# Gate transposes ahead of the residual, gate loads on two queues, and the shift product between two tiles

### What is the reference?

```python
y = einsum('bpi,di->bpd', patches, W) + b
h = layernorm(y) * gamma + beta
# sigmoid attention, 8 heads, tokens of one clip
q, k, v = (layernorm(h) @ W).reshape(b, s, f, h)   # for Wq, Wk, Wv
h = h + relu((sigmoid(q k^T * 8) v) @ Wo)
# 16 experts, 2 of them weighted for each token
x = layernorm(h)
logits = x @ gate_w + gate_b
vals, idx = top_k(logits, 2);  w = softmax(vals)
e = relu(x @ w1[e] + b1[e]) @ w2[e] + b2[e]        # for all 16 e
h = h + layernorm(x + sum(w * e[idx])) * gamma + beta
```

### What does the change do?

The transposes of the first half's gates come ahead of the second half's residual product on TensorE, and VectorE, not ScalarE, copies them out of PSUM. Of the eight gate loads of the first half, the four of the second expert group are issued by ScalarE after it has moved the second half's features; all eight loads of the second half stay on SyncE. The second half's gate store is issued by ScalarE. At the start, one product of zeros stands behind the two weight products, and the shift product moves from ahead of the first embedding group to between its two tiles.

```diff
--- before.py
+++ after.py
@@ -128,12 +128,12 @@
             sem(n) for n in ("act_wf", "act_sq", "act_a", "act_m", "act_xff", "act_t", "act_sig",
                              "act_ysb", "act_oT", "act_xn2", "act_xs2", "act_share", "act_gT", "act_z", "act_root"))
         (dve_link, dve_scaled, dve_wf, dve_shift2, dve_shift, dve_y, dve_pad, dve_hc, dve_xd, dve_a, dve_m,
-         dve_xff, dve_t, dve_ysb, dve_oT, dve_h1b, dve_xn2, dve_gap, dve_gate, dve_lg, dve_part, dve_last, dve_var,
+         dve_xff, dve_t, dve_ysb, dve_oT, dve_h1b, dve_xn2, dve_gap, dve_gate, dve_gT, dve_lg, dve_part, dve_last, dve_var,
          dve_fin, dve_out, dve_roots) = (
              sem(n) for n in (
                  "dve_link", "dve_scaled", "dve_wf", "dve_shift2", "dve_shift", "dve_y", "dve_pad", "dve_hc",
                  "dve_xd", "dve_a", "dve_m", "dve_xff", "dve_t", "dve_ysb", "dve_oT", "dve_h1b", "dve_xn2", "dve_gap",
-                 "dve_gate", "dve_lg", "dve_part", "dve_last", "dve_var", "dve_fin", "dve_out", "dve_roots"))
+                 "dve_gate", "dve_gT", "dve_lg", "dve_part", "dve_last", "dve_var", "dve_fin", "dve_out", "dve_roots"))
         pool_idle, pool_half, pool_rstd, pool_acc = (
             sem(n) for n in ("pool_idle", "pool_half", "pool_rstd", "pool_acc"))
 
@@ -195,6 +195,12 @@
 
         out_rows = out.rearrange("b p d -> (b p) d").rearrange("(t p) d -> p t d", p=T)
 
+        def load_gates(engine, h, c, i):
+            ps = CHUNKS[c]
+            src = g_dram[h, i * EP + ps[0]:i * EP + ps[-1] + 1, :]
+            engine.dma_start(gbc[i * D:(i + 1) * D, h, ps[0]:ps[-1] + 1, :],
+                             src.unsqueeze(0).broadcast_to([D, len(ps), N])).then_inc(ld_g[h][c], 16)
+
         @block.sync
         def _(sp):
             sp.dma_start(norm[:, :], norm_in).then_inc(ld_norm, 16)
@@ -209,14 +215,14 @@
             sp.dma_start(w2_sb[:, :, :], w2_in).then_inc(ld_w2, 16)
 
             for h in range(HALVES):
-                sp.wait_ge(act_gT, h + 1)
-                sp.dma_start(g_dram[h], gT[:, h * N:(h + 1) * N]).then_inc(wr_g[h], 16)
+                if h == 0:
+                    sp.wait_ge(dve_gT, 1)
+                    sp.dma_start(g_dram[h], gT[:, h * N:(h + 1) * N]).then_inc(wr_g[h], 16)
                 sp.wait_ge(wr_g[h], 16)
-                for c, ps in enumerate(CHUNKS):
+                for c in range(len(CHUNKS)):
                     for i in range(2):
-                        src = g_dram[h, i * EP + ps[0]:i * EP + ps[-1] + 1, :]
-                        sp.dma_start(gbc[i * D:(i + 1) * D, h, ps[0]:ps[-1] + 1, :],
-                                     src.unsqueeze(0).broadcast_to([D, len(ps), N])).then_inc(ld_g[h][c], 16)
+                        if (h, i) != (0, 1):
+                            load_gates(sp, h, c, i)
 
             for n, ts in enumerate(FINAL[:-1]):
                 sp.wait_ge(dve_out, n + 1)
@@ -343,6 +349,8 @@
             def move_gT(h):
                 act.wait_ge(pe_gT, h + 1)
                 nc.scalar.copy(gT[:, h * N:(h + 1) * N], bank[SPARE][0:E, 0:N]).then_inc(act_gT, 1)
+                act.wait_ge(act_gT, 1)
+                act.dma_start(g_dram[h], gT[:, h * N:(h + 1) * N]).then_inc(wr_g[h], 16)
 
             def hidden(k):
                 h, p = STEPS[k]
@@ -389,11 +397,13 @@
             move_o(1)
             hidden(0)
             third_squares(1)
-            move_gT(0)
             hidden(1)
             third_norm(1)
             hidden(2)
             move_xs2(1)
+            act.wait_ge(wr_g[0], 16)
+            for c in range(len(CHUNKS)):
+                load_gates(act, 0, c, 1)
             gate_shares(1)
             hidden(3)
             hidden(4)
@@ -622,6 +632,8 @@
             gates_pick(0)
             gates_end(0)
             move_o(1)
+            dve.wait_ge(pe_gT, 1)
+            nc.vector.tensor_copy(gT[:, 0:N], bank[SPARE][0:E, 0:N]).then_inc(dve_gT, 1)
             third_moments(1)
             third_norm(1)
             third_residual(1)
@@ -662,15 +674,17 @@
                     mm(bank[bk][:, :], idle[:, :], idle[:, :].unsqueeze(1).broadcast_to([128, 4, 128]),
                        start=True, stop=True)
 
-            def embed(i):
+            def embed(i, js=(0, 1)):
                 n = min(i, len(LOADS) - 1)
                 pe.wait_ge(ld_x[n], 16)
-                for j, t in enumerate(GROUPS[i]):
+                for j in js:
+                    t = GROUPS[i][j]
                     for c in range(2):
                         at = X_AT[n] + (t - LOADS[n][0]) * ROW + c
                         last = mm(embedded(i)[:, j, :], xT[:, at:at + ROW], wf[:, c, :], start=(c == 0),
                                   stop=(c == 1))
-                last.then_inc(pe_y, 1)
+                if js[-1] == 1:
+                    last.then_inc(pe_y, 1)
 
             def fold_queries():
                 pe.wait_ge(ld_qk, 16)
@@ -832,11 +846,13 @@
                 r = slice(c * D, (c + 1) * D)
                 mm(bank[WF_BANK[c]][:, 0:WIDE], tokw[r, :], centre_scale[r, :], start=True,
                    stop=True).then_inc(pe_wf, 1)
+            keep_warm(1, 7)
+            pe.wait_ge(dve_wf, 1)
+            pe.wait_ge(act_wf, 1)
+            embed(0, (0,))
             mm(bank[SHIFT_BANK][:, 0:WIDE], tokb.broadcast_to([D, ROW]), centre_scale[0:D, :], start=True,
                stop=True).then_inc(pe_shift, 1)
-            pe.wait_ge(dve_wf, 1)
-            pe.wait_ge(act_wf, 1)
-            embed(0)
+            embed(0, (1,))
             embed(1)
             mm(bank[SHIFT2_BANK][:, 0:D + 1], tokbe.broadcast_to([D, ROW]), centre_mean, start=True,
                stop=True).then_inc(pe_shift2, 1)
@@ -896,12 +912,13 @@
             pe.wait_ge(ld_w1, 16)
             project(1)
             layer1(0)
+            gates_first(0)
             residual(1)
-            gates_first(0)
             layer1(1)
             layer1(2)
             pe.wait_ge(ld_w2, 16)
             layer2(0)
+            pe.wait_ge(dve_gT, 1)
             features_first2(1)
             layer1(3)
             gate_logits(1)
@@ -917,7 +934,7 @@
                 layer1(k)
                 layer1(k + 1)
                 if k == 10:
-                    pe.wait_ge(act_gT, 2)
+                    pe.wait_ge(act_gT, 1)
                     pe.wait_ge(pool_acc, pool_sums(EP - 1))
                     collect(0, acc[:, 0, :], first=True).then_inc(pe_fin, 1)
                 layer2(k - 1)
```

### What does the profiler show before the change?

One profiled execution on the slowest core, in us unless ns is written; L12 is line 12 of the kernel. 1 busy time (PEld: TensorE's weight loads), 2 busy tenths in 40 slices (PEclk: granted clock), 3 DMA queues, 4 the chain that ended last, 5 costly groups with the idle time before them and its releaser, 6 DMA issues.

```text
span 67.1 us, 1768 instructions
## 1 busy us (share of the span) xinstructions
PE 59.7 (89%) x648; PEld 33.3 (50%) x648; DVE 37.8 (56%) x137; ACT 38.3 (57%) x119; POOL 24.9 (37%) x31
## 2 busy tenths in 40 slices
PE   4989998989989989999999999999995999997800
PEld 1269985755658638956147243333325333334700
DVE  0233678872671449964423967009440999749670
ACT  0462596677361676129990886575759648480520
POOL 2000868360000140001400068936899197576000
PEclk9999999999999999999999999999999999999985
DMA  0999970000000000000015899801579860300011
GB/s 0 243 294 362 413 299 0 10 0 5 0 0 10 5 10 0 0 0 10 17 37 174 231 233 226 188 21 35 185 265 263 209 138 9 68 0 0 0 32 36
DMA packets 3971, 6.76 MB, mean 101 GB/s; under 512 B 1494, under 2 KB 2812, under 8 KB 3964
## 3 DMA queue, kind: packets, MB, share of 16 engines
q1 hardware_dynamic: 3148, 5.92, 31.8%
q10 hardware_dynamic: 816, 0.74, 3.6%
HBM read 6.37 MB, written 0.29 MB: 99 GB/s over the span
## 4 chain that ended last, share of the span: by engine, by line
PE 48%; POOL 18%; DVE 12%; ACT 8%; issue 7%; POOLq 2%; DVEq 0%
PE bank L798 12%; POOL acc L252 10%; PE bank L807 9%; POOL rstd L239 6%; PE bank L751 5%; PE bank L662 4%; ACT junk L269 3%; PE bank L781 3%; PE bank L759 2%; DVE part L541 2%; PE bank L773 2%; POOLq L44 2%; PE bank L765 2%; DVE ysb L481 2%; ACT twice L297 2%
## 5 line engine op out<-in xcount | busy, mean ns | idle before, releaser
L353 ACT ACTIVATE h1e<-bank,rows 128x448 f32<-128x448 f32 x32 | 17.9, 635 | 7.3 <-PE bank L798 7.3
L239 POOL TENSOR_TENSOR rstd<-var,mhalf 128x2 f32<-128x2 f32 (+1 forms) x11 | 8.7, 794 | 25.5 <-ACT junk L269 15.5
L252 POOL TENSOR_TENSOR acc<-acc,part 128x448 f32<-128x448 f32 x12 | 13.6, 1135 | 4.1 <-DVE part L541 3.0
L798 PE MATMUL bank<-xs,w_sb 64*128 64x448 f32 x64 | 14.6, 568 | 0.0
L807 PE MATMUL bank<-h1e,w_sb 128*64 128x448 f32 x60 | 13.0, 553 | 0.0
L541 DVE SCALAR_TENSOR_TENSOR part<-bank,rows,gbc 128x448 f32<-128x448 f32 (+1 forms) x15 | 9.2, 647 | 6.3 <-PE bank L807 5.4
L798 PEld LDWEIGHTS bank<-xs,w_sb 64*128 64x128 f32 x64 | 5.4, 185 | 7.4 <-issue 7.1
L807 PEld LDWEIGHTS bank<-h1e,w_sb 128*64 128x64 f32 x60 | 3.6, 135 | 6.8 <-ACT h1e L353 4.2
L248 POOL TENSOR_TENSOR acc<-acc,xs 64x448 f32<-64x448 f32 x2 | 2.3, 1128 | 6.5 <-DVE acc L541 6.5
L671 PE MATMUL bank<-wf,xT 128*128 128x130 f32 x32 | 4.1, 280 | 0.2 <-DVE wf L580 0.2
L671 PEld LDWEIGHTS bank<-wf,xT 128*128 128x128 f32 x32 | 3.7, 190 | 0.5 <-DVE wf L580 0.4
(11 more groups left out here) (96 smaller groups left out, 81.9 us busy)
## 6 DMA issues: line engine op xcount, KB each, us to landing
gbc<-gates_dram SPq DMA_DIRECT2D x4, 448.0 KB, 6.6
w_sb<-in_w_dram SPq DMA_DIRECT2D x2, 512.0 KB, 5.6
gbc<-gates_dram SPq DMA_DIRECT2D x8, 112.0 KB, 2.7
gbc<-gates_dram SPq DMA_DIRECT2D x4, 224.0 KB, 3.8
vo_w<-in_vo_dram SPq DMA_DIRECT2D x1, 384.0 KB, 4.9
xT<-in_x_dram SPq DMA_DIRECT2D x1, 260.0 KB, 4.1
qk_w<-in_qk_dram ACTq DMA_DIRECT2D x1, 256.0 KB, 4.3
const<-in_const_dram ACTq DMA_DIRECT2D x1, 218.0 KB, 4.3
```

The source lines that it names most:

```text
L239: nc.gpsimd.tensor_tensor(rstd[r, n, at], var[r, n, at], mhalf[r, at], ALU.pow).then_inc(pool_rstd, 1)
L252: nc.gpsimd.tensor_tensor(acc[:, h, :], acc[:, h, :], part[:, k % 3, :], ALU.add).then_inc(pool_acc, 1)
L353: nc.scalar.activation(h1e[:, k % 3, i, :], bank[Z_BANK[k % 2][i]][:, 0:N], ACT.Relu, bias=b12T[:, 2 * p + i:2 * p + i + 1]).then_inc(act_ ...
L798: mm(bank[Z_BANK[k % 2][i]][:, 0:N], w1_sb[r, p, :], xs2[r, h * N:(h + 1) * N], start=True, stop=True).then_inc(pe_z, 1)
```

### How long did it take before?

| what | value |
|---|---|
| time, median of 3 runs | 72.95 us (70.59 to 76.42) |
| the profiled execution's time | 68.94 us |
| its span | 67.1 us |
| mean granted TensorE clock | 0.984 |
| TensorE products busy | 59.7 us (89%) |
| ScalarE busy | 38.3 us (57%) |
| VectorE busy | 37.8 us (56%) |
| GpSimd busy | 24.9 us (37%) |
| gate loads of 112 KB, issue to landing | 2.7 us (median of 8) |
| gate loads of 224 KB | 3.8 us (median of 4) |
| gate loads of 448 KB | 6.6 us (median of 4) |
| gate stores of 28 KB | 2.7 us (median of 2) |

### Did it help?

Run time went up by 1.9%.

The changed kernel took 71.36 us (median of 6 runs, 70.32 to 73.23), the kernel before 69.94 us in its 6 runs of the same comparison (68.48 to 76.42). Disturbed runs are left out of every ratio of a kernel's time to the time before, while some of the profiles further on are of such runs and are read for their waits and stages alone. The ratio is 1.0189, with a 95% interval of 1.0138 to 1.0239. A second comparison gave 1.0268 (1.0086 to 1.0450). The change makes the kernel slower, by about 1.3 us, where 0.8% faster was forecast; whether it is more or less than 2% slower is not settled, since both intervals hold 2%.

The account below looks back on a forecast made before the run. TensorE runs almost without a gap from 29 to 50 us, then GpSimd's sums and the product waiting for them pace it. 0.86 - 0.25 - 0.05 gives about 0.55 us gained: 72.3 us predicted, range 69.8 to 74.4.

Parts of the forecast that it names:

- 0.86 us gained by earlier gates: Product waiting for GpSimd's sums: gates land sooner, sums end 1.5 us sooner, TensorE can use only 0.86 us.
- less 0.3 us: Costs set against the gain: 0.25 us for the shift product at the start, and a further 0.05 us.
- ScalarE's issues: Ahead of ScalarE's hidden layer: four gate loads take about 1.8 us to issue and fit its 1.94 us idle time.
- The strongest other way: Gate loads: queues delay each other, early chunks after 38.5 us, dense stretch 1.5 us longer, near 74.2 us; over 2% slower: 0.16.
- the forecast's middle band: Whole kernel: time within 2% of the kernel before, chance 0.58.
- The last chunk: VectorE's part at 45.19: 3.21 us idle read as the last gate load, about 45.1; two queues bring about 43.
- The sooner store: Gate store on SyncE: leaves at about 31.1 us instead of 32.04, with transposes ahead of the residual and VectorE copying.
- The start: First embedding group: the 0.38 us shift product, moved between two tiles on the path, loses 0.25 us.
- The product of zeros: Start of the kernel: the one product of zeros hides behind VectorE's copy.
- The second features: Second half: residual ends 0.4 us later, ScalarE saves 0.51 us of copying; features about level, 0.1 us at most.

### Why was the prediction wrong?

The forecast was 0.8% faster: 0.86 us gained by earlier gates, less 0.3 us. Measured was 1.9% slower. Its time of 72.3 us lay near the 71.36 us by luck: the three earlier runs of the kernel before had a median of 72.95 us, and six have 69.94. Its levels do not add up to the tenth either: 72.95 less 0.55 is 72.4 us and not 72.3, and 1.5 us more is 74.45 and not 74.2.

**The main cause: the second expert group's first gates land too late.** This is the step that failed: the forecast judged the two queues by the last load only. A step's multiplication needs the gates of both groups, and the very first step needs a load of 112 KB of each. Before, SyncE issued these two as its first and second. The change has SyncE issue all of the first group, and ScalarE the second group's first load 1.7 us after SyncE's start. Beside the first group's large chunks that load took 6.1 us to land, where 112 KB on SyncE's queue took 2.8 us. VectorE stood 1.96 us for it and TensorE 1.31 us behind VectorE, in the stretch where TensorE had had almost no gap. The gates part alone, with the old start, had a ratio of 1.0189 (1.0097 to 1.0282), as much as the whole change; in its profile TensorE stood 0.56 and 1.88 us for parts that lacked gates. With the same late order on a single queue the kernel had 1.0409 (1.0206 to 1.0611) and TensorE stood 2.84 us for the first gated part. With the second group's two small loads back on SyncE, and ScalarE still issuing the large ones, TensorE's waits for gated parts were gone, and the time from the second half's project products to the collecting product was 23.53 us, against 24.22 and 24.29 with the change and 23.75 before. That last kernel has no ratio, so that the recovery is shown in the profile and not in the time.

The other profile of the change, with a first store of 3.6 us instead of 1.5, has no such wait. There both queues began together, the second group's first load took 3.2 us, and 0.47 us were lost in another way: ScalarE's issues made its hidden layer 0.42 us late, and the last gates came no sooner, so that nothing was won.

**The strongest other way had the mechanism, at three times its size.** It said that the queues would hold each other up, that the early chunks would land after 38.5 us and that TensorE's dense stretch would grow by 1.5 us. The landing was at 41.35 us, and the stretch grew by 0.5 us in the profiles. The 1.9% lie in the forecast's middle band, within 2%, to which it gave 0.58; what the forecast had wrong is the sign. The late first gates could have been worked out before the run: the new issue order was in the diff, and a 448 KB load took 5.9 to 7.2 us.

**The last chunk: right in what waited, too much in what two queues give.** The forecast read the 3.21 us ahead of VectorE's fifth part as a gate load, although the profile names TensorE. In the profile before, the last 448 KB load landed 7.2 us after its issue, at 45.1 us, where the part starts; the forecast wanted it at about 43 us, 2.1 us sooner. Counted from the second half's project products, this part starts 1.0 us sooner in one profile of the change and 0.5 us later in the other.

**Right in size, but not kept: 0.86 us at the collecting product.** In the profile of the change with the fast store the wait for GpSimd at this product was gone, so the gain was made, and TensorE's 1.31 us for the first part took it back; in the other profile the wait was 0.90 us. With transposes first, VectorE's copy and all loads on SyncE the stretch took 22.84 us, 0.91 less than before, and the wait at the collecting product was gone. But with a first store of 3.2 us the same kernel took 24.88 us there, and in time its ratio is 0.9950 (0.9834 to 1.0067).

**The sooner store.** It was put at 31.1 us from a start level with before. It left at 31.99 and 32.11 us; less the 0.8 and 0.9 us that the start had lost, that is 31.2 us, 0.1 us from the forecast. What was not foreseen is the landing: the first store took 1.5 us in some profiles and 3.1 to 3.6 us in others, of kernels with the same store, and 2.5 us in one more. In one profile of the change this took back all of the head start.

**ScalarE's issues fit in one of the two profiles of the change.** They took 2.4 and 2.7 us, not 1.8. After a store of 1.5 us they begin early enough, and ScalarE's gap stays 1.95 us. After a store of 3.6 us they end late: the hidden layer starts 0.42 us later against the stream and TensorE waits 0.24 us for it.

**The start: 0.42 us where 0.25 us was put.** The shift product between the tiles is on the path with its full time from start to start, 0.42, 0.42 and 0.41 us in three profiles, and 0.73 us in a fourth whose products ran at a slower pace. With the start of the change alone the ratio is 1.0045 (0.9979 to 1.0110). The product of zeros did hide behind the copy: from VectorE's copy to the first embedding product it is 0.41 us with it and without it (4.45 to 4.86, and 4.14 to 4.55).

**The second features, 0.05 us late, were sized well:** from the project products to their transposes 6.51 us against 6.45.

**The division stays open.** How the 1.3 us divide between the parts is not known: the profiles put 0.8 to 0.9 us on the start and 0.5 on the gates, the ratios 0.3 and 1.3 us, so that the two ways of counting differ by 0.5 to 0.8 us for each part. The profile before had the fastest start of all the profiles here, which makes the first split too hard on the start. The ratios are not free of this pace either: with four small loads added on ScalarE, an execution of 71.10 us that the ratio includes had begun at half pace. The ratio of 1.0409 rests on two executions of that kernel.

### What carries over to other kernels?

When loads are split over two queues, split them by when they are needed, not by what they hold: every consumer waits for the slower of its two loads. Judge a reordering by the first wait and by the last, and ask at each what stands behind it; here VectorE's 2.46 us for a late chunk reached TensorE only as 0.64 us at the product that collects GpSimd's sums, and 1.96 us for the first chunk cost TensorE 1.31. Before a product is moved into a place "between" two others, count its whole time from start to start, unless the rows show a gap there.

### What did the hardware show that was not expected?

**The pace of the first products differs between executions of the same code.** The weight products at 3.61 us are the same in all kernels here. They took 0.49, 0.60, 0.69 or 0.81 us. In one kernel with the old start the embedding then ran at half pace to the end of its first 16 records (timeline of the kernel with the gates part on SyncE alone):

```profile
3.61 0.81 PE L843 MATMUL bank<-norm,tokw 64*128 64x130 f32 x4
...
4.86 3.81 PE L680 MATMUL bank<-wf,xT 128*128 128x130 f32 x16
```

Before, the 16 records took 2.03 us. The column of the granted clock says 1.00 in this stretch, 2.4 GHz, so it does not show what set the pace. The first addition came at 7.04 us and the project products at 29.61 instead of 27.31: 2.3 us that no edit explains, since nothing ahead of them differs from before. The Trainium skill, "TensorE: Matmul & The Clock Gate", section "What's actually happening", says that the number of slow products at the start differs from run to run of one kernel; these profiles agree in that it differs. Of the eight profiles without the product of zeros, six ran at half pace until 7 us or later; of the three with it, none did, though their weight products took 0.69, 0.81 and 0.81 us. That may be what the zeros are good for. Three profiles do not show it.

**The first gate store, 28 KB to DRAM, took 1.5 us in seven of the eleven profiles and 2.5 to 3.6 us in four.** Both kinds came with the same program: 1.5 and 3.6 us with the change, 1.5 and 3.2 us with its gates part on SyncE alone. No run shows what makes the difference.
